# Cross-attention of a decoder layer: score slots issued in twos, with the filler work regrouped between them

**Profiler page.** The page is one execution under the profiler, slowest core; times in us unless marked ns, Lnnn a source line. Parts: engine busy times, 40 slices in busy tenths (PEclk is TensorE's granted clock), DMA queues, the critical chain, the costliest instruction groups (busy, mean ns, idle before and its releaser), DMA issues.

```text
span 1502.4 us, 33730 instructions
## 1 busy us (share of the span) xinstructions
PE 1315.5 (88%) x11138; PEld 1182.9 (79%) x11138; DVE 907.6 (60%) x2823; ACT 646.6 (43%) x1474; POOL 420.7 (28%) x387
## 2 busy tenths in 40 slices
PE   4999999999897699999999999999975518988987
PEld 4888998998786588888888888888865417877887
DVE  4676567557545366666666666666557534544567
ACT  3533434334332255555555555555542204544532
POOL 2233223224312311111111111111006662323453
PEclk9999999999998699999999999999985558999999
DMA  7699100000002445454555555554304322322264
GB/s 182 149 236 247 32 0 0 0 0 0 18 13 49 126 110 114 115 116 120 120 120 119 119 122 119 120 120 117 79 9 126 116 76 70 101 80 86 89 160 138
DMA packets 117837, 143.96 MB, mean 96 GB/s; under 512 B 24112, under 2 KB 101280, under 8 KB 117744
## 3 DMA queue, kind: packets, MB, share of 16 engines
q1 hardware_dynamic: 111024, 127.21, 36.1%
q0 software_dynamic: 6160, 15.69, 3.2%
q10 hardware_dynamic: 576, 0.07, 0.0%
HBM read 75.61 MB, written 42.15 MB: 78 GB/s over the span
## 4 chain that ended last, share of the span: by engine, by line
PE 59%; issue 14%; POOL 9%; DVE 8%; SPq 2%; DMA 2%; ACT 2%; another core or an unknown queue 0%; POOLq 0%; DVEq 0%; ACTq 0%
PE psum L725 19%; PE psum L961 7%; PE psum L995 5%; PE psum L976 5%; PE psum L981 5%; POOL routed_y L686 4%; POOL routed_h L671 3%; PE psum L846 2%; SPq L465 2%; PE psum L843 2%; PE psum L832 2%; PE psum L933 2%; PE psum L1022 2%; PE psum L714 1%; PE psum L1008 1%
## 5 line engine op out<-in xcount | busy, mean ns | idle before, releaser
L1830 DVE CUSTOM_DVE_ANT_0 junk<-psum,biasq 112x375 f32<-112x375 f32 x512 | 270.0, 546 | 116.5 <-PE psum L961 78.2
L1435 ACT ACTIVATE pr<-psum 125x448 f32<-125x448 f32 x384 | 202.7, 544 | 115.5 <-PE psum L981 107.1
L981 PE MATMUL psum<-qst,kst 97*125 97x224 f32 x768 | 225.8, 353 | 0.0
L961 PE MATMUL psum<-kst,qst 96*112 96x376 f32 x512 | 185.7, 371 | 12.4 <-DVE smax L1830 10.7
L981 PEld LDWEIGHTS psum<-qst,kst 97*125 97x125 f32 x768 | 146.2, 190 | 8.0
L976 PE MATMUL psum<-flagk,negbig 125*125 125x448 bf16 x384 | 139.0, 362 | 4.0 <-DMA qst<-negm 3.8
L566 POOL TENSOR_TENSOR rs<-rs,neg_half 112x1 f32<-112x1 f32 x32 | 18.3, 571 | 388.1 <-DVE rs L1808 388.1
L961 PEld LDWEIGHTS psum<-kst,qst 96*112 96x112 f32 x512 | 91.3, 179 | 41.9 <-DVE smax L1830 36.7
L686 POOL DMA_INDIRECT routed_y<-yb,yrow x61 | 59.3, 972 | 136.5 <-ACT yb L1565 134.8
L995 PE MATMUL psum<-pr,vaug 125*32 125x112 f32 x3072 | 93.7, 262 | 0.0
L995 PEld LDWEIGHTS psum<-pr,vaug 125*32 125x32 f32 x3072 | 70.3, 109 | 15.4 <-issue 6.1
(11 more groups left out here) (308 smaller groups left out, 3443.5 us busy)
## 6 DMA issues: line engine op xcount, KB each, us to landing
kst<-khi SPq DMA_DIRECT2D x64, 376.0 KB, 5.5
routed_h<-in_route_pad SPq DMA_DIRECT2D x6, 3640.0 KB, 41.1
kst<-klo SPq DMA_DIRECT2D x32, 376.0 KB, 6.7
ctxT<-in_ctxT SPq DMA_DIRECT2D x32, 375.0 KB, 5.2
hblk<-routed_h SPq DMA_DIRECT2D x61, 130.0 KB
qst<-qhi SPq DMA_DIRECT2D x128, 56.0 KB, 2.2
h<-routed_y SPq DMA_DIRECT2D x16, 448.0 KB, 5.2
stage<-in_e SPq DMA_DIRECT2D x21, 256.0 KB
```

The costliest lines, as they stand in the source:

```text
L961: pe.matmul(bank[max_bank(n, hd)][0:T, 0:S2E], head(qst[par][0:ROWS], hd), pair(kst[par][0:ROWS], hd // 2), start=True, stop=True).then_in ...
L981: mm = pe.matmul(bank[q % 3][0:KP, cols(i, 2 * T)], pair(kst[par], n)[:, cols(q // HPB, KP)], both(qst[par], n), start=False, stop=True, s ...
L1435: nc.scalar.activation(pr[q % PROBS][:].rearrange("k i q -> k (i q)"), bank[q % 3][0:KP, 0:GT], ACT.Exp, scale=1.0 / HD ** 0.5).then_inc(s ...
L1830: nc.vector.tensor_tensor_reduce(out=junk[:, hd % 2, :], in0=bank[max_bank(n, hd)][0:T, 0:S2], in1=biasq[:, par, :], scale=1.0, scalar=-3e ...
```

**Starting point.**

| what | value |
|---|---|
| median of three runs | 1503.42 us (1499.79 to 1507.14) |
| profiled execution, its own time | 1504.27 us |
| its span | 1502.4 us |
| PE busy | 1315.5 us (88%) |
| DVE busy | 907.6 us (60%) |
| ACT busy | 646.6 us (43%) |
| the 100 us from 700 to 800 us: PE, DVE, ACT busy | 98.65, 66.09, 56.08 us |
| granted TensorE clock in that stretch | 1.00 |
| one row maximum on DVE (112x375), mean | 546 ns |

**Reference program.**

```python
def _L0_xattn_ref(query, key, value, mask, wq, wk, wv, w_out):   # query [32,112,256], key = value = ctx [32,375,256]
    H, hd = 16, 16
    Q = split(jnp.einsum('bsd,ed->bse', query, wq))
    K = split(jnp.einsum('bsd,ed->bse', key, wk))
    V = split(jnp.einsum('bsd,ed->bse', value, wv))
    scores = jnp.einsum('bhqd,bhkd->bhqk', Q, K) / np.sqrt(hd)
    scores = jnp.where(mask[:, None, :, :] == 1, jnp.float32(-1000000000.0), scores)
    attn = jax.nn.softmax(scores, axis=-1)
    out = jnp.einsum('bhqk,bhkd->bhqd', attn, V)
    return jnp.einsum('bsd,ed->bse', out.transpose(0, 2, 1, 3).reshape(B, Sq, D), w_out)
...
x = x + _L0_xattn_ref(_layernorm(x, axis=-1), ctx_1024, ctx_1024, mask, ...)
```

**Modification.** The table that spread the 16 maxima singly between the scores is gone. Slots now go in twos: two masks, then four scores. Maxima go in twos between these groups. The first half of the key projection stands ahead of the first scores and the second half ahead of the fourth pair of maxima; the second batch of values stands behind the last scores; the transpose of the maxima stands behind the value projection. ScalarE and VectorE issue their parts in the matching order.

```diff
-MAXIMA = ((0, 1, 0, 0), (1, 1, 1, 0), (1, 1, 0, 1), (0, 1, 0, 0), (1, 1, 0, 0), (1, 1, 1, 0), (1, 0, 0, 1), (0, 1, 0, 0))
...
 # TensorE, step(t, par, first, following)
-                for q in range(SLOTS):
-                    maxima = following >= 1 and q < len(MAXIMA)
-                    mask_scores(t, par, q)
-                    for i in range(HPB // 2):
-                        score(t, par, q, i)
-                        if maxima:
-                            row_max(*nxt, heads_at(q, i))
-                    if q % HPB == 1 and q > HPB:
-                        for earlier in range(q - HPB - 1, q - 1):
-                            weighted_values(t, par, earlier)
-                    elif q == 1 and not first:
-                        for earlier in range(SLOTS - HPB, SLOTS):
-                            weighted_values(*prev, earlier)
-                    if maxima:
-                        row_max(*nxt, heads_at(q, 2))
-                    if q in (1, 2) and following >= 2 and not first:
-                        project_k(*far, q - 1)
-                    ... transpose_o at q == 3, transpose_h at 4, transpose_on at 5, project_q at 6, project_out at 7
-                    if maxima:
-                        row_max(*nxt, heads_at(q, 3))
-                    ... at q == 8 transpose_max, then project_v 0 and 1
+                def maxima(n):
+                    if following >= 1:
+                        row_max(*nxt, range(2 * n, 2 * n + 2))
+                def scores(q):
+                    mask_scores(t, par, q)
+                    mask_scores(t, par, q + 1)
+                    for i in range(HPB):
+                        score(t, par, q + i // 2, i % 2)
+                maxima(0)
+                project_k(*far, 0)
+                scores(0)
+                maxima(1)
+                for q in range(SLOTS - HPB, SLOTS):
+                    weighted_values(*prev, q)
+                scores(2)
+                maxima(2)
+                project_k(*far, 1)
+                maxima(3)
+                transpose_o(*prev)
+                scores(4)
+                maxima(4)
+                transpose_h(*far)
+                for q in range(HPB):
+                    weighted_values(t, par, q)
+                transpose_on(*prev)
+                maxima(5)
+                scores(6)
+                maxima(6)
+                project_q(*far)
+                project_out(*prev)
+                scores(8)
+                maxima(7)
+                project_v(*far, 0)
+                project_v(*far, 1)
+                transpose_max(*nxt)
+                scores(10)
+                for q in range(HPB, 2 * HPB):
+                    weighted_values(t, par, q)
 # ScalarE, step: new order
+                high_k 0; exponentials 0, 1; copy_pv; exponentials 2, 3; high_k 1; exponentials 4, 5
+                copy_h; copy_on; exponentials 6, 7; high_q; exponentials 8, 9
+                copy_v 0, copy_v 1; negate_max; high_context; exponentials 10, 11
 # VectorE, step: new order
+                largest(0); low_k 0; largest(1); largest(2); low_k 1; largest(3); normalise_heads
+                largest(4); largest(5); largest(6); low_q; add_row; largest(7)
+                normalise; low_context   (as before)
...
```

More of the change, by code:

```diff
@@ L347, in ring_turn @@
             return 16 * (i // RINGS + 1)
-        def heads_at(q, place):
-            n = sum(sum(x) for x in MAXIMA[:q]) + sum(MAXIMA[q][:place])
-            return range(n, n + MAXIMA[q][place])
         def max_bank(row, hd):
@@ new lines, in scores @@
+                    mask_scores(t, par, q + 1)
+                    for i in range(HPB):
+                        score(t, par, q + i // 2, i % 2)
+                maxima(0)
+                if following >= 2 and not first:
+                    project_k(*far, 0)
+                scores(0)
+                maxima(1)
+                if not first:
+                    for q in range(SLOTS - HPB, SLOTS):
+                        weighted_values(*prev, q)
+                scores(2)
+                maxima(2)
@@ new lines, in step @@
+                if following >= 2 and not first:
+                    project_k(*far, 1)
+                maxima(3)
+                if not first:
+                    transpose_o(*prev)
+                scores(4)
+                maxima(4)
+                if following >= 2:
+                    transpose_h(*far)
+                for q in range(HPB):
+                    weighted_values(t, par, q)
+                if not first:
+                    transpose_on(*prev)
+                maxima(5)
@@ new lines, in step @@
+                scores(6)
+                maxima(6)
+                if following >= 2:
+                    project_q(*far)
+                if not first:
+                    project_out(*prev)
+                scores(8)
+                maxima(7)
+                if following >= 2:
+                    project_v(*far, 0)
+                    project_v(*far, 1)
+                if following >= 1:
+                    transpose_max(*nxt)
+                else:
+                    transpose_group(0)
@@ L1456, in step @@
                 prev, nxt, far = ahead(t, par, -1), ahead(t, par, 1), ahead(t, par, 2)
[L1457 to L1478, removed]
+                if following >= 2:
+                    high_k(*far, 0)
+                exponentials(t, par, 0)
+                exponentials(t, par, 1)
+                if not first:
+                    copy_pv(*prev)
+                exponentials(t, par, 2)
+                exponentials(t, par, 3)
+                if following >= 2:
+                    high_k(*far, 1)
+                exponentials(t, par, 4)
+                exponentials(t, par, 5)
+                if following >= 2:
+                    copy_h(*far)
+                if not first:
+                    copy_on(*prev)
+                exponentials(t, par, 6)
+                exponentials(t, par, 7)
+                if following >= 2:
+                    high_q(*far)
+                exponentials(t, par, 8)
+                exponentials(t, par, 9)
+                if following >= 2:
+                    copy_v(*far, 0)
+                    copy_v(*far, 1)
+                if following >= 1:
+                    negate_max(*nxt)
+                if context:
+                    high_context(*ahead(t, par, 3))
+                if following == 0:
+                    keep_h(0)
+                exponentials(t, par, 10)
+                exponentials(t, par, 11)
             def last_mlp(m):
@@ L1859, in step, with largest @@
                 prev, nxt, far = ahead(t, par, -1), ahead(t, par, 1), ahead(t, par, 2)
[L1860 to L1873, removed]
+                def largest(n):
+                    if following >= 1:
+                        maxima(*nxt, range(2 * n, 2 * n + 2))
+                largest(0)
+                if following >= 2:
+                    low_k(*far, 0)
+                largest(1)
+                largest(2)
+                if following >= 2:
+                    low_k(*far, 1)
+                largest(3)
+                if not first:
+                    normalise_heads(*prev)
+                largest(4)
+                largest(5)
+                largest(6)
+                if following >= 2:
+                    low_q(*far)
+                if not first:
+                    add_row(*prev)
+                largest(7)
                 if norm:
```

**Estimate beforehand.** TensorE was taken to bound the cross-attention; -0.7 - 0.2 + 0.6 = -0.3 us a row, times about 29 full rows, gave -8 us, so 1495 us, with a range of 1482 to 1511 us.

**After the run.** The kernel now needs 0.69% more time.

| | before | after |
|---|---|---|
| median of the runs | 1503.79 us (8 runs, 1499.79 to 1507.14) | 1513.43 us (8 runs, 1509.65 to 1518.3) |
| ratio after to before | | 1.0069, 95% interval 1.0050 to 1.0089 |
| span of the profiled execution | 1502.4 us | 1516.5 us |
| PE busy between 600 and 1000 us, clock 1.00 in both | 393.45 us | 391.65 us |
| one row between 600 and 1000 us, mean of 20 | 18.76 us | 19.19 us |

The kernel became slower by 0.7%, 9.6 us, where 8 us faster was forecast. The mean row is taken from the first and the last start of the low half of the context, which is made once a row. These are its rows of the kernel before and of the kernel after, from the query on that tile between 600 and 1000 us (least/median/greatest length in ns, first and last start in us, form): (986.7 - 611.6) / 20 = 18.76 us, (997.0 - 613.2) / 20 = 19.19 us.

A forecast was written before the change was run, and what follows sets the result against it.

The forecast's parts named there:

- waits removed: On TensorE, maxima waiting for VectorE's bank and the transpose of h waiting for low keys mostly go: -0.7 us a row.
- fewer changes to float32 work: On TensorE, float32 work stands in six clumps instead of nine, each maximum ahead of values costing time: -0.2 us a row.
- waits added: New TensorE waits for pairs of maxima behind VectorE and for the split context at the key projection: +0.6 us a row.
- The bound: TensorE bounds the cross-attention, busy over 98% at full clock; reordered matmuls cost the same, only losses between them can change.
- The fifth pair of maxima: On TensorE, it waits about 0.4 us because VectorE queues the fourth pair behind the second low half of the keys.
- pairs elsewhere: Other pairs of maxima on TensorE waiting behind VectorE: another 0.1 us a row.
- The key projection's wait for the split context: First key projection on TensorE needs the context's low half, landing about when TensorE arrives: 0.1 us a row.
- The strongest way to the other side: At row start, late split context and negated maxima hold TensorE 0.7 us more a row: 1515 us; slower by over 0.5%: 0.22.

**Why the prediction was wrong.**

The forecast was 0.3 us a row less, from waits removed (-0.7 us), fewer changes to float32 work (-0.2 us) and waits added (+0.6 us). The kernel came out 0.43 us a row longer, 1513.4 us against 1503.8 us. The step that failed is the size of the waits added: they measured 1.47 us a row.

**The bound.** It was said that TensorE bounds the cross-attention and that only what it loses between matmuls can change. That held: the granted clock was 1.00 in both between 600 and 1000 us, every kernel measured here holds the same number of matmuls (11138), and the time moved by up to 2.6% with their order alone.

**Waits removed, 0.7 us.** The trace of before has two waits of single maxima for VectorE, 0.39 and 0.09 us, and one of the transpose of h, 0.24 us: 0.72 us in a row. In the trace of after all three are gone, and the waits of the pairs stand under the next term. Right.

**Fewer changes to float32 work, 0.2 us.** By difference 0.25 us a row (0.75 us more waits, a row 0.50 us longer). It was not isolated in a run.

**Waits added, 0.6 us: this is the term that failed.** They measured 1.47 us a row.

- The fifth pair of maxima, behind the fourth pair and the second low half of the keys on VectorE, was put at 0.4 us and measured 0.40 us.
- Another 0.1 us was put down for pairs elsewhere, without a working; they measured 0.51 us: 0.37 us at the seventh pair, 0.14 us at the fourth. Between the sixth and the seventh pair stand only two slots of scores, 0.82 us. The two banks come round more slowly: 0.59 us from the issue of a pair to VectorE's start on it, then about 1.03 us for both reductions. The next matmul could go out 0.17 us after the first, but VectorE could only start on the result much later. The Trainium skill, TensorE: Matmul & The Clock Gate, section Single matmul latency, gives (398 + N) / 2.4 ns for a single bf16 matmul with K = 128 and M = 128 at the high clock, an estimate of 322 ns for N = 376. The profile shows 0.33 to 0.34 us for a lone maximum of the kernel before (K = 96, M = 112, f32 in the profile) at a granted clock of 1.00, which is close; the ends of matmuls are modelled in it, so the 0.59 us to VectorE's start is the firmer number.
- The key projection's wait for the split context was put at 0.1 us and measured 0.56 us: 0.47 us of wait and 0.09 us in its first matmuls. 0.26 us of it is that the low half of the context took 1.20 us instead of 0.94 us.

So of the 0.87 us that this term lacked, 0.41 us are the fourth and the seventh pair and 0.46 us the key projection.

**The main cause** of the slower kernel: the maxima in twos come back to their two PSUM banks sooner than VectorE clears them, at the fifth and at the seventh pair. With the fourth pair reduced ahead of the low half of the keys on VectorE, and the seventh pair issued behind the query projection on TensorE, no matmul less, the changed kernel went from 1513.4 to 1489.4 us; with the first of these two moves alone, which gives room to the fifth pair, it went to 1502.4 us. That is 24 us in a kernel that had lost 9.6 us, so without these two waits the change would have been a gain of 1%, more than the 0.5% that was forecast. The fifth pair's 0.4 us stood in the forecast; the seventh pair's did not.

**The second cause.** GpSimd makes its mask bias when the last scores are done, and with the second batch of values behind these it starts 0.10 us ahead of the low half of the context on VectorE. With the values put back ahead of the scores the low half of the context took 0.94 us again, the key projection's wait fell by 0.26 us, and the kernel took 1503.8 us, 9.7 us less. The Trainium skill, SBUF — State Buffer, section Who interferes with whom, says that a VectorE instruction with two SBUF inputs contends with a GpSimd instruction that reads SBUF, and that the order of issue decides who blocks. The traces agree: the one that starts second is the longer one, the context with 1.20 us after the change, the bias with 1.77 us before it against 1.50 us. The Trainium skill, SBUF — State Buffer, section Summary: rules for kernel authors, has the second one to issue fully blocked until the first finishes. Here the context ran and ended (711.02) while the bias was still running (until 711.22), having lost 0.26 us, and the measurement decides.

**The strongest way to the other side** was named as a late context and late negated maxima that hold TensorE 0.7 us more a row, at 1515 us. The time was close by luck, the mechanism right only in part: 0.46 us a row more than counted came from the context, 0.41 us from pairs of maxima, and between 600 and 1000 us of the kernel after no mask matmul waited for the negated maxima. With the first half of the key projection alone put back behind the first scores the kernel took 1513.5 us, no less: the masks then waited for the exponentials of the row before, which ScalarE does behind the rounding of the context. The wait for the context is there, but moving the projection out of its way did not give it back. With the projection moved early in the kernel before, that kernel took 1541.6 us instead of 1503 us: TensorE waited 0.98 us for the context, and a maximum that had stood behind the projection waited 0.39 us more for VectorE.

**Left open.** The mean rows between 600 and 1000 us differ by 0.43 us, which would be 12.5 us over 29 rows; the 28 rows counted directly differ by 10.3 us, since the eight of them outside that window took 18.96 us on average before and 19.16 us after. What made those rows of the kernel before longer was not looked into. Of the 14.1 us between the two profiled executions 0.8 us arose ahead of these rows and 3.0 us behind them; no run took these apart. Nor was the saving of 0.25 us a row from fewer changes to float32 work measured alone.

**What to carry to other kernels.**

When work that goes round between two engines through two buffers is grouped, write down for each group the time from its issue until the other engine starts, plus that engine's time for the whole group, and compare it with what stands between two groups; a group of two that comes back sooner waits every time, and one such wait of 0.4 us in each of 29 rows is 12 us. Read the distances between starts, since a wait inside a group of matmuls shows as a longer group and not as idle time. Before a move is charged to the wait that it uncovers, see what the next instruction would wait for: here, with the key projection moved behind the first scores, the masks in front of them waited 0.34 us for exponentials, and the kernel was no faster.

**What the runs showed of the hardware.**

- A subtraction on VectorE with both inputs in SBUF (128x750) took 0.94 us where it met no GpSimd operation, and 1.20 us where a GpSimd operation on 112x375 had started 0.10 us before it; where VectorE was first it kept 0.94 us and the GpSimd operation took 1.77 us instead of 1.50 us.
- From the issue of the first of two 376-column matmuls to the start of VectorE's read of its bank passed 0.59 us at the sixth pair and 0.52 us at the eighth (725.07 to 725.59), with VectorE idle before both, though the next matmul could go out 0.17 us after it.
- The first two matmuls of the key projection took 0.44 to 0.45 us instead of 0.35 us to the next start in the rows shown where they had waited for the context, and 0.36 us with the projection behind the first scores, where they had not.
